# Summing squares over eight chunks: one strided reduction, or three folding adds

## The chip, the cores and the metric

The kernel runs on one core of one Trainium2 chip. The metric is the time on the device, in microseconds (us), as the median of several runs. Engines are named as in the profile: PE (TensorE), PEld (its weight loads), DVE (VectorE), ACT (ScalarE), POOL (GpSimd), SP (SyncE, which issues most of the transfers).

## What is computed

A small vision transformer layer over 64 images of 3 x 112 x 112. Each 16 x 16 patch, with four copies of the image shifted by one pixel, gives one token; 49 tokens an image, 3136 in all. Only the first step is touched by the change: the layer norm over the 3840 values of a patch and its projection to 192.

```
t  = patches of [x, x shifted left, right, up, down]       # (tokens, 3840)
mu, var = mean(t), var(t)
h  = ((t - mu) * rsqrt(var + 1e-5) * gamma + beta) @ W + b   # (tokens, 192)
h  = h + attention(layernorm(h))       # 12 heads of 16
h  = h + experts(layernorm(h))         # top 1 of 8, 192 -> 768 -> 192
```

## The kernel before

It works in three stages. In the block stage the tokens are embedded, 128 at a time: 25 blocks. Then come 32 pairs of images for the attention, and after the routing 32 tiles of 128 rows for the experts. All data is float32.

A block's input is `x_mem[ring]`, 121 partitions x 8 chunks x 128 tokens, in a ring of four: the distinct pixels of a patch are spread over partitions and chunks. Since a pixel occurs up to five times in the shifted copies, the weights are folded beforehand (`weff`), and pixels with one multiplicity share a row. For block b:

- SP loads `x_mem` (L393), after `tok_mm` and `sq_done` of block b-4.
- ACT squares it into `sq[par]` (L733), a pair of buffers of 121 x 8 x 128.
- DVE sums the squares over the eight chunks into `sqr[par]`, 121 x 128 (`sum_squares`, L977).
- PE multiplies the chunks with `weff` (L511) into one of four banks, then multiplies `sqr` with a column of weights (L514), which gives each token its mean square. Both end in `tok_mm`. Behind that it transposes the normalised block b-3 (L520).
- DVE copies mean and mean square from the bank to `tok_st` (L1040, L1041).
- POOL makes of them the inverse deviation, in three instructions of one element a partition: `tok_m` (L875), `tok_var` (L877), `tok_rs` (L879, a power).
- DVE scales the bank and adds the bias, giving `hb` (L1050), takes its statistics `bn` (L1017) and `mv` (L1020). SP stores `hb` (L398).
- POOL makes the next inverse deviation of `mv`: `ve` (L869) and `rs` (L871, a power). DVE then gives `xn` (L1058), the normalised block.

Each engine runs its own loop over the blocks, unrolled by four, and keeps to others only by semaphores. The order within one round i is written out by hand. DVE: `tok_st` of block i-1, the sum of squares of block i+1, `xn` of block i-2, then `hb`, `bn` and `mv` of block i-1. POOL: `tok_m`, `tok_var`, `tok_rs` of block i-1, then `ve` and `rs` of block i-1. PE: block i, then the transpose of block i-3. A first sum, of block 0, stands ahead of the loop, where the weights are prepared.

The body of the loop on DVE is

```
if b := block(-1):
    token_statistics(b)
if (b := block(1)) and not is_first(b):
    sum_squares(b)
if b := block(-2):
    first_norm(b)
if b := block(-1):
    embed(b)
```

Of the kernel before, what the change touches and what calls it, by code (L numbers as in the profile page):

```python
# [12 lines left out]
AX = mybir.AxisListType.X  # L13
# [102 lines left out]
def at_least(eng, sem, value):  # L116

    if not isinstance(value, int) or value > 0:
        eng.wait_ge(sem, value)
# [66 lines left out]
def build(nc, consts, xcol, wtok, gamma_beta, tok_b, wqkv, bqkv, wproj, bproj, wrouter, brouter, w1, b1, w2, b2, out):  # L186
    assert PAIRS % 4 == 0 and TILES % 4 == 0
    with ExitStack() as ctx:
        def sb(name, shape, dt=F32):
            return ctx.enter_context(nc.sbuf_tensor(name, shape, dt))  # L190
# [4 lines left out]
        def sem(name):  # L195
            return ctx.enter_context(nc.semaphore(name))
# [27 lines left out]
        sq = [sb(f"sq{i}", [KROWS, CHUNKS, 128]) for i in range(2)]  # L224
        sqr = [sb(f"sqr{i}", [KROWS, 128]) for i in range(2)]
# [104 lines left out]
        hb_out = [sem(f"hb_out{i}") for i in range(2)]  # L330
        h0_in = [sem(f"h0_in{i}") for i in range(4)]
        xp_done = sem("xp_done")
        sq_done, sqr_done, tok_mm = sem("sq_done"), sem("sqr_done"), sem("tok_mm")
        st_done, m2_done, var_done, tok_rstd, hb_done = (
            sem("st_done"), sem("m2_done"), sem("var_done"), sem("tok_rstd"), sem("hb_done"))
# [603 lines left out]
        def _(dve):  # L939
# [34 lines left out]
            def sum_squares(b):  # L974
                dve.wait_ge(sq_done, b.n + 1)
                at_least(dve, tok_mm, b.n - 1)
                dve.tensor_reduce(sqr[b.par][:, :], sq[b.par][:].rearrange("k c t -> k t c"), AX, ALU.add).then_inc(sqr_done, 1)  # L977

            sum_squares(FIRST_BLOCK)
            dve.wait_ge(c1_mm, 1)  # L980
            dve.tensor_scalar(c1[:], c1_ps[:, 0:DIM], cst[:, C_MEAN], None, ALU.mult).then_inc(c1_sb, 1)
# [79 lines left out]
            def block_body(block):  # L1061
# [8 lines that stand above are left out]
# [250 lines left out]
```

## Time and profile before

| | before |
|---|---|
| median of 3 runs | 526.59 us (524.75 to 529.83) |
| the profiled execution | 528.96 us |
| its span | 527.1 us |
| PE, PEld busy | 474.3 us (90%), 413.6 us (78%) |
| DVE busy | 311.9 us (59%) |
| ACT, POOL busy | 177.2 us (34%), 276.3 us (52%) |

The busy shares are means over three stages with different limits, so they don't say what bounds the stage with the sum in it. PE's records include time in which a matmul is only in the pipe. A record of a DVE or POOL instruction contains time in which the instruction has been sent off and waits for something inside the engine; a wait for a semaphore lies ahead of the record and shows as idle time.

### The profile page before, as it was taken

To read this page: it belongs to the slowest core of one execution; us is meant where nothing else is said; L and a number is where in the kernel's file an instruction comes from. 1 tells how busy PE (TensorE), PEld (TensorE's weight loads), DVE (VectorE), ACT (ScalarE), POOL (GpSimd) and SP (SyncE) were. 2 spreads that over 40 slices of the span, in tenths; PEclk is the share of its full clock that TensorE was granted. 3 is DMA by queue.
4 is the path that set the end of the run, shared out by engine and by line. 5 is a ranking of instruction groups with operands and counts; after the bars stand their busy time and mean duration, and the time that the engine had idled before them with its cause. 6 is when DMAs were issued, how large, how long until landed. Compare 5 with 4: busy or idle time off the path is not lost.

```text
span 527.1 us, 14415 instructions
## 1 busy us (share of the span) xinstructions
PE 474.3 (90%) x4442; PEld 413.6 (78%) x4443; DVE 311.9 (59%) x859; ACT 177.2 (34%) x414; POOL 276.3 (52%) x525
## 2 busy tenths in 40 slices
PE   5899999988999999999999995139999999999993
PEld 3699988876777777777777774029999999999993
DVE  7899999968778787877777786951111111111111
ACT  2343333324444444444444443012222222222220
POOL 0034444467777777777777772450544445445432
PEclk9899999989999999999999998558999999999998
DMA  8945555422121212122111211313556565665650
GB/s 220 275 142 182 190 170 175 144 87 75 51 64 57 60 56 64 53 65 56 57 57 57 59 47 34 91 46 106 145 184 192 140 187 150 179 201 172 172 138 5
DMA packets 29114, 60.70 MB, mean 115 GB/s; under 512 B 4585, under 2 KB 19721, under 8 KB 29085
## 3 DMA queue, kind: packets, MB, share of 16 engines
q1 hardware_dynamic: 25354, 51.41, 32.9%
q0 software_dynamic: 3584, 8.71, 6.4%
q8 instruction: 15, 0.25, 0.2%
q10 hardware_dynamic: 146, 0.22, 0.2%
q14 instruction: 15, 0.11, 0.1%
HBM read 50.69 MB, written 10.37 MB: 116 GB/s over the span
## 4 chain that ended last, share of the span: by engine, by line
PE 67%; DVE 11%; issue 10%; POOL 5%; DMA 4%; SPq 1%; ACT 0%; POOLq 0%; DVEq 0%
PE pt_ps L699 11%; PE s_ps L688 8%; PE qk_ps L543 8%; PE s_ps L569 6%; PE v_ps L558 6%; PE o_ps L602 5%; PE pt_ps L580 4%; PE qk_ps L688 4%; PE v_ps L688 4%; PE o_ps L594 3%; DVE sqr L977 2%; PE t_ps L520 2%; DMA w_sb<-wtok 2%; PE t_ps L610 2%; DVE bn L1017 2%
## 5 line engine op out<-in xcount | busy, mean ns | idle before, releaser
L1216 DVE TENSOR_TENSOR yb<-pt_ps,b_sb 128x192 f32<-128x192 f32 x32 | 11.4, 358 | 128.2 <-PE pt_ps L699 128.2
L856 POOL TENSOR_TENSOR km<-qk,cst 96x294 f32<-96x294 f32 x128 | 83.7, 682 | 6.6 <-PE s_ps L569 5.9
L699 PE MATMUL pt_ps<-w_sb,hT 128*128 x384 | 68.0, 328 | 1.9 <-ACT hT L822 1.0
L699 PEld LDWEIGHTS pt_ps<-w_sb,hT 128*128 128x128 f32 x384 | 61.6, 190 | 3.2 <-issue 3.2
L863 POOL TENSOR_TENSOR pr<-ex,rden 128x294 f32<-128x294 f32 x64 | 43.3, 678 | 27.1 <-DVE rden L1000 27.1
L543 PE MATMUL qk_ps<-xp,wqkv_sb 97*96 97x98 f32 (+1 forms) x512 | 50.6, 251 | 1.9 <-ACT xp L749 1.9
L977 DVE TENSOR_REDUCE sqr<-sq 121x128 f32<-121x1024 f32 x25 | 48.5, 1942 | 0.5 <-ACT sq L733 0.5
L688 PE MATMUL s_ps<-gT,x_mem 96*128 96x128 f32 (+1 forms) x384 | 48.1, 284 | 0.5 <-ACT gT L828 0.5
L543 PEld LDWEIGHTS qk_ps<-xp,wqkv_sb 97*96 97x96 f32 (+1 forms) x512 | 46.4, 164 | 2.4 <-ACT xp L749 1.4
L688 PEld LDWEIGHTS s_ps<-gT,x_mem 96*128 96x128 f32 (+1 forms) x384 | 47.4, 199 | 0.9 <-ACT gT L828 0.9
L924 POOL DMA_INDIRECT out<-res,s_at x32 | 32.4, 1012 | 29.5 <-POOL s_at L921 29.5
L913 POOL DMA_INDIRECT g<-token_rows,g_at x32 | 31.9, 995 | 26.5 <-POOL g_at L910 26.5
L869 POOL TENSOR_TENSOR ve<-mv,cst 128x1 f32<-128x1 f32 x57 | 10.8, 190 | 64.5 <-DVE mv L1020 64.5
L733 ACT ACTIVATE sq<-x_mem 121x1024 f32<-121x1024 f32 x25 | 26.3, 1057 | 42.5 <-DMA x_mem<-xcol 41.4
L773 ACT COPY prT<-pt_ps 128x384 f32<-128x384 f32 x64 | 27.6, 482 | 37.0 <-PE pt_ps L580 36.9
L569 PE MATMUL s_ps<-km,qk 96*64 96x294 f32 x256 | 38.8, 424 | 0.0
L511 PE MATMUL pt_ps<-weff,x_mem 121*128 121x193 f32 x208 | 37.9, 335 | 0.4 <-issue 0.4
L989 DVE TENSOR_REDUCE smx<-s_ps 128x6 f32<-128x294 f32 x64 | 29.3, 458 | 14.9 <-PE s_ps L569 14.9
L766 ACT COPY qk<-qk_ps 96x392 f32<-96x392 f32 x32 | 15.5, 484 | 66.8 <-PE qk_ps L543 66.8
L558 PE MATMUL v_ps<-wqkv_sb,xp 97*64 97x96 f32 (+1 forms) x512 | 36.0, 262 | 0.7 <-DVE hb L1050 0.7
L511 PEld LDWEIGHTS pt_ps<-weff,x_mem 121*128 121x128 f32 x208 | 34.8, 194 | 2.1 <-issue 1.2
L822 ACT ACTIVATE hT<-s_ps 128x384 f32<-128x384 f32 x32 | 15.7, 490 | 61.6 <-PE s_ps L688 61.6
(161 smaller groups left out, 902.3 us busy)
## 6 DMA issues: line engine op xcount, KB each, us to landing
x_mem<-w SPq DMA_DIRECT2D x32, 576.0 KB
x_mem<-xcol SPq DMA_DIRECT2D x25, 512.0 KB, 3.3
token_rows<-row SPq DMA_DIRECT2D x64, 73.5 KB
w_sb<-w SPq DMA_DIRECT2D x32, 144.0 KB, 2.2
w_sb<-wtok SPq DMA_DIRECT2D x8, 336.0 KB, 7.0
h<-token_h SPq DMA_DIRECT2D x64, 36.8 KB
token_h<-hb SPq DMA_DIRECT2D x24, 96.0 KB, 1.6
w_sb<-wtok SPq DMA_DIRECT2D x8, 96.0 KB, 5.7
```

Of the source, the lines that this page charges most:

```text
L511: pe.matmul(y[:, 0:DIM + 1], xt[b.ring][:, c, :], weff[:, c, :], start=(c == 0), stop=(c == CHUNKS - 1))
L543: mm = pe.matmul(qk_ps[0:HALF, m * PAIR_TOKENS:(m + 1) * PAIR_TOKENS], wqkv_sb[0:kr, k, m * HALF:(m + 1) * HALF], xp[p.par][0:kr, k, 0:PAI ...
L558: mm = pe.matmul(v_ps[odd * SLOT:(odd + 1) * SLOT, a * HALF:(a + 1) * HALF], xp[p.par][0:kr, k, a * SEQ:a * SEQ + SLOT], wqkv_sb[0:kr, k, ...
L569: mm = pe.matmul(s_ps[gr][a * SLOT:(a + 1) * SLOT, 0:HG * SEQ], qk[p.par][:, 2 * gr, a * SEQ:a * SEQ + SLOT], km[:, gr, a].rearrange("k h ...
L688: mm = pe.matmul(h_ps[t.par][hb][:, i * TILE:(i + 1) * TILE], w1s[t.par][0:kr, k, f * 128:(f + 1) * 128], gT[0:kr, k, :], start=(k == 0), ...
L699: mm = pe.matmul(out_ps[t.par][:, 0:DIM], hT[t.par][:, f, :], w2_sb[:, bass.ds(e, 1), f, :].rearrange("p e d -> p (e d)"), start=(f == 0), ...
L856: last = pool.tensor_tensor(km[:, gr, a], k, heads, ALU.mult)
L863: pool.tensor_tensor(pr[:, gr * HG:(gr + 1) * HG, 0:SEQ], ex[:, gr], rden[:, gr].unsqueeze(2).to_broadcast([128, HG, SEQ]), ALU.mult)\
L913: pool.indirect_dma_start(g[t.ring][:, :], None, rows_dram[:, :], bass.IndirectOffsetOnAxis(ap=g_at[t.ring][:, 0:1], axis=0))\
L924: pool.indirect_dma_start(out_rows, bass.IndirectOffsetOnAxis(ap=s_at[t.par][:, 0:1], axis=0), res[t.par][:, :], None, bounds_check=TOKENS ...
L977: dve.tensor_reduce(sqr[b.par][:, :], sq[b.par][:].rearrange("k c t -> k t c"), AX, ALU.add).then_inc(sqr_done, 1)
L989: dve.tensor_reduce(smx[:, gr], v, AX, ALU.max).then_inc(smax, 1)
```

## The change

The reduction reads each token's eight squares with a stride of 128 elements. In its place come three additions: chunks 4 to 7 are added onto chunks 0 to 3 in place (512 elements a partition), of these the upper two onto the lower two (256), and the last addition writes `sqr` (128). Each of the first two raises a new semaphore, `fold_done`, for which DVE itself waits before the next. What ACT and PE wait for is as before.

```
--- before.py
+++ after.py
@@ -330,6 +330,7 @@
         xp_done = sem("xp_done")
+        fold_done = sem("fold_done")
@@ -974,7 +975,12 @@
             def sum_squares(b):
                 dve.wait_ge(sq_done, b.n + 1)
                 at_least(dve, tok_mm, b.n - 1)
-                dve.tensor_reduce(sqr[b.par][:, :], sq[b.par][:].rearrange("k c t -> k t c"), AX, ALU.add).then_inc(sqr_done, 1)
+                x = sq[b.par]
+                dve.tensor_tensor(x[:, 0:4], x[:, 0:4], x[:, 4:8], ALU.add).then_inc(fold_done, 1)
+                dve.wait_ge(fold_done, 2 * b.n + 1)
+                dve.tensor_tensor(x[:, 0:2], x[:, 0:2], x[:, 2:4], ALU.add).then_inc(fold_done, 1)
+                dve.wait_ge(fold_done, 2 * b.n + 2)
+                dve.tensor_tensor(sqr[b.par][:], x[:, 0], x[:, 1], ALU.add).then_inc(sqr_done, 1)
```

## Rows read from the trace of the kernel before

**Rows 1.** The page: the chain that ended last, shares of the span by line.

```profile
PE pt_ps L699 11%; PE s_ps L688 8%; PE qk_ps L543 8%; PE s_ps L569 6%; PE v_ps L558 6%; PE o_ps L602 5%; PE pt_ps L580 4%; PE qk_ps L688 4%; PE v_ps L688 4%; PE o_ps L594 3%; DVE sqr L977 2%; PE t_ps L520 2%; DMA w_sb<-wtok 2%; PE t_ps L610
```

**Rows 2.** Windows: stretch, length, PE, PEld, DVE, ACT, POOL busy, clock, DMA share, GB/s.

```profile
60.00:80.00 20.00, 19.17 (x115) 17.08 (x113) 18.70 (x39) 7.88 (x12) 9.53 (x29) 1.00 0.57 185
```

**Rows 3.** Timeline, DVE and POOL in one block: start, length (us), engine, line, operation.

```profile
59.37 0.18 DVE L1020 BATCH_NORM_AGGREGATE mv<-bn 128x2 f32<-128x6 f32 x1 [0.16 <-DVE bn L1017]
59.48 0.16 DVE L1040 COPY tok_st<-pt_ps 128x1 f32<-128x1 f32 x1
59.63 0.19 POOL L869 TENSOR_TENSOR ve<-mv,cst 128x1 f32<-128x1 f32 x1 [1.88 <-DVE mv L1020]
...
59.69 1.95 DVE L977 TENSOR_REDUCE sqr<-sq 121x128 f32<-121x1024 f32 x1
59.90 0.55 POOL L871 TENSOR_TENSOR rs<-ve,cst 128x1 f32<-128x1 f32 x1
...
60.41 0.19 POOL L875 TENSOR_TENSOR tok_m<-tok_st 128x1 f32<-128x1 f32 x1
...
60.95 0.55 POOL L879 TENSOR_TENSOR tok_rs<-tok_var,cst 128x1 f32<-128x1 f32 x1
...
61.55 0.38 DVE L1058 TENSOR_SCALAR xn<-hb,mv,rs 128x192 f32<-128x192 f32 x1
...
61.84 0.42 DVE L1050 SCALAR_TENSOR_TENSOR hb<-pt_ps,tok_rs,c 128x192 f32<-128x192 f32 x1
...
62.29 0.36 DVE L1017 BATCH_NORM_STATS2 bn<-hb 128x6 f32<-128x192 f32 x1
...
62.81 0.18 DVE L1020 BATCH_NORM_AGGREGATE mv<-bn 128x2 f32<-128x6 f32 x1 [0.16 <-DVE bn L1017]
```

**Rows 4.** Timeline: the first and the last of the long run of sums.

```profile
32.17 1.93 DVE L977 TENSOR_REDUCE sqr<-sq 121x128 f32<-121x1024 f32 x1
...
104.25 1.91 DVE L977 TENSOR_REDUCE sqr<-sq 121x128 f32<-121x1024 f32 x1
```

**Rows 5.** Timeline, PE's weight loads.

```profile
43.68 2.60 PEld L511 LDWEIGHTS v_ps<-weff,x_mem 121*128 121x128 f32 x16
...
46.68 2.60 PEld L511 LDWEIGHTS o_ps<-weff,x_mem 121*128 121x128 f32 x16
...
61.69 0.30 PEld L514 LDWEIGHTS o_ps<-cst,sqr 121*128 121x128 f32 x2 [0.39 <-DVE sqr L977]
```

**Rows 6.** Timeline, where hb waits for tok_rs.

```profile
111.49 0.55 POOL L879 TENSOR_TENSOR tok_rs<-tok_var,cst 128x1 f32<-128x1 f32 x1
...
112.08 0.42 DVE L1050 SCALAR_TENSOR_TENSOR hb<-o_ps,tok_rs,c 128x192 f32<-128x192 f32 x1 [2.26 <-POOL tok_rs L879]
```

**Rows 7.** DVE additions and comparisons with two SBUF inputs: min/median/max ns.

```profile
L984 DVE TENSOR_TENSOR weff<-weff,c x8: 352/354/358, 23.8 to 25.6; 121x192 f32<-121x192 f32 x8
...
L1176 DVE TENSOR_TENSOR tile_oh<-r_div,iota_b x1: 1225/1225/1225, 335.9 to 335.9; 128x1024 bf16<-128x1024 bf16 x1
```

**Rows 8.** DVE and POOL at once, in the routing stage: timeline, and POOL's line.

```profile
337.05 1.22 DVE L1180 TENSOR_TENSOR slot_oh<-r_mod,iota_b 128x1024 bf16<-128x1024 bf16 x1
...
337.21 1.54 POOL L374 TENSOR_TENSOR tile_v<-tile_oh,vals 128x256 bf16<-128x256 bf16 x1 [11.58 <-DVE tile_oh L1176]
...
338.18 1.64 DVE L1180 TENSOR_TENSOR slot_oh<-r_mod,iota_b 128x1024 bf16<-128x1024 bf16 x1
...
L374 POOL TENSOR_TENSOR tile_v<-tile_oh,vals x8: 615/1076/1601, 337.2 to 345.1; 128x256 bf16<-128x256 bf16 x8
```

**Rows 9.** Timeline, xn beside POOL's multiplications.

```profile
124.78 1.32 POOL L863 TENSOR_TENSOR pr<-ex,rden 128x294 f32<-128x294 f32 x2
...
124.91 1.31 DVE L1058 TENSOR_SCALAR xn<-hb,mv,rs 128x192 f32<-128x192 f32 x1
```

**Rows 10.** Timeline, a small POOL copy amid DVE operations.

```profile
349.72 1.42 DVE L374 TENSOR_TENSOR tile_v<-tile_oh,vals 128x256 bf16<-128x256 bf16 x4
349.99 0.19 POOL L910 COPY g_at<-gather_at 128x1 uint32<-128x1 uint32 x1
```

## The prediction

> **What bounds the kernel now.** I read the page's chain that ended last first. Over the whole span it is mostly PE, and the changed line, the strided sum of squares, is on it with 2% [rows 1]. So the change can only matter in the block stage, where that sum runs. The window view of that stage shows DVE busy 18.70 us of 20 and PE 19.17 of 20, at a granted clock of 1.00 [rows 2]: either could be the bound. The timeline of one block tells which [rows 3]. On DVE the order is: mv of the last block, two tiny tok_st operations, the sum (1.95 us), xn, hb, bn, mv again, with no idle time except 0.16 us before mv. That is DVE's own round. The last two reductions of the long run of equal rounds start at 32.17 and 104.25 us, with 21 rounds between them (numbers 4 to 25 of the 25) [rows 4]: 72.08 / 21 = 3.43 us a round. A round without a loop branch takes 3.36 (59.69 to 63.05); where the loop turns it is longer, hence the mean.
>
> PE is not the bound: its weight loads for one block start 3.00 us after those of the block before, and when it has caught up it waits for the sum (0.39 us at 61.69) [rows 5]. What it loses where its loop turns I allow with 0.1, an estimate from DVE's rounds, whose mean is 0.07 above a round without a turn: 3.1 us at most.
>
> The third candidate is POOL, only 9.5 us busy in 20 [rows 2], but it is a latency chain: after mv come ve, rs, tok_m, tok_var, tok_rs, each waiting for the one before or queued behind it, and hb needs tok_rs. In [rows 3] mv ends at 59.37 + 0.18 = 59.55; tok_rs ends at 60.95 + 0.55 = 61.50. Where hb really waits for tok_rs it starts 0.04 us after it ends [rows 6], so hb could start at 61.54, 1.99 us after mv ended. It starts at 61.84. From hb's start to the end of the next mv (62.81 + 0.18 = 62.99) is 1.15 us. The loop through POOL is therefore 1.99 + 1.15 = 3.14 us long, hidden behind DVE's 3.43 by only 0.29 us. That small cover is the heart of the case.
>
> **The change, part by part.** Removed: one reduction of 1.95 us a block. It reads with a stride of 128 elements and takes (1.95 - 0.15) / 1024 = 1.76 ns an element, the 0.15 being the price of the one-element tok_st beside it [rows 3].
>
> Added: three adds with both inputs in SBUF, of 512, 256 and 128 elements. Two rows of that kind, 192 elements in 0.354 us and 1024 in 1.225 [rows 7], give (1.225 - 0.354) / 832 = 1.047 ns an element. (The second is of a narrower type; the nearest row to the adds is the first, and the second gives the slope only.) The adds come to 0.354 + 320 x 1.047 = 0.689, 0.354 + 64 x 1.047 = 0.421 and 0.354 - 64 x 1.047 = 0.287, together 1.40 us. Between them stand two waits on a semaphore of the engine itself. The same pattern, hb then bn, costs 62.29 - 61.84 - 0.42 = 0.03 us; bn then mv, with an extra semaphore step, costs 0.16 [rows 3]. So 1.46 us, at most 1.72. I take 1.46: the wait values are prepared while the add in front runs. Taken alone, the saving on DVE is 0.49 us (at least 0.23) a block. Behind the waiting adds on DVE stand xn, hb, bn and mv; for hb PE's bank and the store wait, for mv POOL waits.
>
> What of it reaches the end: DVE's round would be 3.43 - 0.49 = 2.94, below the POOL loop of 3.14 and PE's 3.1. If nothing else changed, the round would be 3.14 and the gain 0.29 x 21 = 6.1 us. The first three sums are free either way: PE's start-up work sets the pace there, so I cost them at nothing (if that cover were gone, 3 x 0.49 = 1.5 us of gain). Input transfers stay hidden: the DMA engines are busy 0.57 of the time now [rows 2], and would be 0.57 x 3.43 / 3.14 = 0.62.
>
> **The added cost.** The new adds read two SBUF tensors each, the old reduction one. The trace of before has one place where such adds meet POOL's two-input instructions [rows 8]. A DVE slot_oh add takes 1.22 us alone; the next, dispatched at 338.18 while POOL works, 1.64. The POOL instruction begins at 337.21 and takes 1.54 us, its median is 1.076 and its minimum 0.615. The numbers fit strict turns: POOL starts really when the add stops at about 338.18 (0.09 before its record ends) and then needs 0.57 (to 338.75); the next add starts when POOL is done and then needs its 1.1. The same is seen the other way: xn, 0.38 us alone [rows 3], took 1.31 when it met two POOL multiplications, and ended just after them [rows 9]. POOL's small chain runs in just the 1.95 us after mv in which the sum runs [rows 3]: the reduction let it pass, the adds may not.
>
> The Trainium skill says the same of the cause: by "SBUF — State Buffer", section "SBUF: two separate sides", VectorE and GpSimd share one pair of ports, taken as an exclusive lock for a whole instruction, by a VectorE operation with two SBUF inputs too when the GpSimd one reads SBUF. By that rule the adds hold up POOL's chain and the sum is the loss worked out next; without it, it is the gain of 6.1 us above. For large POOL operations the trace agrees, with a POOL median of 1.076 us against a minimum of 0.615 [rows 8].
>
> How long the chain becomes (time from the end of mv). ve starts at 0.08 and passes. The first add starts at 0.14, as the reduction does now, and holds till about 0.14 + 0.69 - 0.08 = 0.75. rs would start at 0.35 and waits till 0.75: 0.40 us late. The second and third adds (to about 1.25 and 1.6) meet tok_m or tok_var, and xn meets tok_rs. If rs holds the way only for a moment, those brushes add 0.1; that is a delay of 0.5, or 0.4 with luck. If it holds it for all its 0.55 us, the second add starts only at about 1.25 and keeps tok_m, due 0.51 us after rs at 1.26, waiting for its 0.27 us of reading, to 1.52; xn then holds up tok_rs by some 0.15: 0.40 + 0.26 + 0.15 = 0.8 in all. Between 0.40 and 0.80 I take 0.60. The loop is 3.14 + 0.60 = 3.74 us, DVE waits before hb, and PE has 0.6 us to spare. The cost is (3.74 - 3.43) x 21 = 6.5 us. The ends: 3.54 gives +2.3 us, 3.94 gives +10.7.
>
> What speaks against it: the POOL operations here have one element a partition. A one-element POOL copy at 349.99, in the middle of a run of DVE two-input operations, took 0.19 us, no more than the small POOL operations of [rows 3] take, which meet nothing [rows 10]. But that run holds four operations in 1.42 us, 0.355 or less each, so one of them begins by 350.08, within 0.09 us of the copy's start, and the copy may only have slipped in between two. The lower end of the delay is zero: nothing here could make POOL's chain shorter.
>
> **The rivals.**
> Rival 1, the other side: one-element POOL operations are not held up. Then the round is 3.14 and the time falls by 6.1 us, 1.2%. For it: the copy [rows 10]. Against it: the large ones in [rows 8, 9] and that the adds fall right on rs. It decides at a delay of 0.29 us: below it the change gains.
> Rival 2, only a brush: the delay is 0.3 to 0.5 us and the small gain of cover is spent: 0 to +4 us, no change that can be measured.
> Rival 3, adds and POOL operations strictly in series, the whole 1.46 us added to the chain: 3.14 + 1.46 = 4.60, or +24.6 us. Against it: three adds can block at most three times, and POOL's chain outlasts them.
> Rival 4, the adds cost what the reduction did (1.72 us and more): with no delay on POOL, 3.43 - 0.23 = 3.20 a round, -4.8 us.
> A lower TensorE clock from PE's longer gaps is left aside: it is 1.00 in this stage [rows 2].
>
> **How the numbers follow.** The profiled execution took 528.96 us (span 527.1), the median of the runs is 526.59. The sum on its own time is 528.96 + 6.5 = 535.5; 2.4 less against the median, 533.1. Chances: delay of 0.4 to 0.8 us (528.9 to 537.3) 0.65, of which the part above +1% is 0.47; rival 1 (520.5) 0.18; rival 2 0.10; rival 4 0.04; rival 3 or worse 0.03. The range, 520 to 537.5, takes in rival 1, as both signs are open; the forecast's own is 528.9 to 537.3. About 1% (5.3 us) is what a measurement of this kernel can tell from no change. Faster by over 1%: 0.15 (most of rival 1 and a little of 4); slower by over 1%: 0.50; within: 0.35.
>
> **What would show it.** In the changed profile: the three adds near 0.69, 0.42 and 0.29 us, or up to 0.5 longer if POOL holds them up; rs and tok_m with records well above 0.55 and 0.19 in the block stage, which is the delay itself; DVE idle before hb, released by tok_rs, 0.1 to 0.8 us each; the 21 rounds at 3.5 to 3.9 us; nothing changed after the block stage. I am wrong if rs stays at 0.55 and rounds shrink to 3.14 (rival 1), or if rounds stay set by DVE with no idle before hb.

## The result and the profile after

The changed kernel takes 540.3 us (median of 6 runs, 536.63 to 543.3), the kernel before 529.24 us beside it (6 runs); the ratio is 1.0231, with a 95% interval of 1.018 to 1.0282. The medians lie 11.1 us apart: the change costs a little over 2%. The profiled execution took 539.8 us, its span is 538.0. The executions of one kernel here differ by several us (after the change 536.63 at a mean granted clock of 0.961, 543.3 at 0.945; the profiled one of `e3_fold_short_chain` below took 530.38 us, its others 521.06 to 522.41), so block-stage times are compared inside the traces.

The page's chain by line, beside [rows 1]:

```profile
PE pt_ps L700 10%; PE qk_ps L544 8%; PE s_ps L689 7%; PE s_ps L570 6%; PE v_ps L559 5%; PE o_ps L603 5%; PE pt_ps L581 4%; DMA g<-token_rows,g_at 4%; PE qk_ps L689 3%; PE v_ps L689 3%; PE o_ps L595 3%; POOL rs L872 3%; POOL tok_rs L880 3%; POOL ve L870 2%; PE t_ps L521 2%
```

The sum of squares has left the chain; POOL's small operations have come into it. One round of the block stage, timeline of DVE and POOL after the change, to be laid beside [rows 3]:

```profile
62.07 0.18 DVE L1026 BATCH_NORM_AGGREGATE mv<-bn 128x2 f32<-128x6 f32 x1 [0.16 <-DVE bn L1023]
62.17 0.12 DVE L1046 COPY tok_st<-pt_ps 128x1 f32<-128x1 f32 x1
...
62.32 0.69 DVE L979 TENSOR_TENSOR sq<-sq 121x512 f32<-121x512 f32 x1
62.33 0.73 POOL L870 TENSOR_TENSOR ve<-mv,cst 128x1 f32<-128x1 f32 x1 [1.38 <-DVE mv L1026]
...
63.05 0.42 DVE L981 TENSOR_TENSOR sq<-sq 121x256 f32<-121x256 f32 x1
63.14 0.74 POOL L872 TENSOR_TENSOR rs<-ve,cst 128x1 f32<-128x1 f32 x1
63.50 0.29 DVE L983 TENSOR_TENSOR sqr<-sq 121x128 f32<-121x128 f32 x1
...
63.85 0.19 POOL L876 TENSOR_TENSOR tok_m<-tok_st 128x1 f32<-128x1 f32 x1
63.98 0.38 DVE L1064 TENSOR_SCALAR xn<-hb,mv,rs 128x192 f32<-128x192 f32 x1 [0.19 <-POOL rs L872]
64.11 0.29 POOL L878 TENSOR_TENSOR tok_var<-tok_st,tok_m 128x1 f32<-128x1 f32 x1
...
64.49 0.55 POOL L880 TENSOR_TENSOR tok_rs<-tok_var,cst 128x1 f32<-128x1 f32 x1
...
65.07 0.42 DVE L1056 SCALAR_TENSOR_TENSOR hb<-pt_ps,tok_rs,c 128x192 f32<-128x192 f32 x1 [0.71 <-POOL tok_rs L880]
```

DVE is done with the sum at 63.79, 1.54 us after mv ended (62.25), where the reduction needed 2.09. It then stands idle for 0.71 us before hb. POOL's records have grown: ve 0.73 us in place of 0.19, rs 0.74 in place of 0.55, tok_var 0.29 in place of 0.19. That is 0.54 + 0.19 + 0.10 = 0.83 us, and hb starts 65.07 - 62.25 = 2.82 us after mv, where it could have started after 1.99 before: the whole difference. With the 1.15 us from hb to the next mv this plain round is 3.97 us.

ve ends at 63.06, just after the first add's record (63.01); rs ends 0.41 us after the second add's (63.47), so it began its 0.55 us about 0.14 before that end. Counted back in the same way, ve began its 0.19 us 0.14 before the end of the first add. Both began to work when the add beside them was about over.

Over the stage, from the lines of ve, the first add and the last two adds (ns, min/median/max), and from the view of waits:

```profile
L870 POOL TENSOR_TENSOR ve<-mv,cst x22: 189/726/733, 31.3 to 113.3; 128x1 f32<-128x1 f32 x22
...
L979 DVE TENSOR_TENSOR sq<-sq x25: 680/692/694, 21.3 to 113.3; 121x512 f32<-121x512 f32 x25
...
L981 DVE TENSOR_TENSOR sq<-sq x25: 424/425/426, 22.0 to 114.0; 121x256 f32<-121x256 f32 x25
...
L983 DVE TENSOR_TENSOR sqr<-sq x25: 291/292/294, 22.5 to 114.5; 121x128 f32<-121x128 f32 x25
...
DVE hb L1056 <- POOL tok_rs L880: 13.1, 23, 0.8
```

The adds cost what they were priced at and are never held up; POOL is. hb waits for tok_rs in 23 blocks, 13.1 us in all.

ve's minimum of 189 ns has a meaning. In 16 of the 22 rounds ve is held and takes 0.67 to 0.73 us. In the other 6 the adds start 0.08 us or more after ve, mostly where DVE's loop turns; ve passes and a later POOL operation is held. Timeline after the change, such a round:

```profile
58.55 0.19 POOL L870 TENSOR_TENSOR ve<-mv,cst 128x1 f32<-128x1 f32 x1 [1.27 <-DVE mv L1026]
58.81 0.55 POOL L872 TENSOR_TENSOR rs<-ve,cst 128x1 f32<-128x1 f32 x1
...
59.07 0.69 DVE L979 TENSOR_TENSOR sq<-sq 121x512 f32<-121x512 f32 x1
59.33 0.48 POOL L876 TENSOR_TENSOR tok_m<-tok_st 128x1 f32<-128x1 f32 x1
```

tok_m takes 0.48 us in place of 0.19. rs, in progress 0.26 us before the add, is neither lengthened by it nor lengthens it. These six rounds take 3.52 to 3.79 us, the others 3.82 to 4.10.

The window view, beside [rows 2]:

```profile
60.00:80.00 20.00, 17.33 (x102) 15.58 (x102) 14.89 (x48) 6.56 (x10) 12.18 (x26) 1.00 0.55 166
```

DVE fell from 18.70 to 14.89 us of 20, and PE from 19.17 to 17.33: both have room, at the same clock. POOL rose from 9.53 to 12.18 without a single instruction more.

Where the 10.9 us of span went: from the first hb (30.76 before, 30.06 after) to the 23rd (106.36 and 115.92) the mean round is 75.60 / 22 = 3.44 us before and 85.86 / 22 = 3.90 after. The block stage starts 0.7 us earlier and ends 9.56 later. The last 1.3 us come behind it: 0.7 between the 23rd hb and the first `row` add of the attention, where TensorE's clock was below full in both (0.85 from 100 to 110 us before, 0.72 from 110 to 120 after), and 0.5 behind the last one.

### The profile page after: what moved, and what is told of

It is laid out like the page before. It is cut to its first block, busy times and chain, and to the rows that moved or that the text cites. A ratio compares the mean times of both kernels' runs of the same rounds, so it can differ in the third digit from the quotient of the medians.

```text
span 538.0 us, 14493 instructions
## 1 busy us (share of the span) xinstructions
PE 477.0 (89%) x4442; PEld 415.4 (77%) x4443; DVE 302.4 (56%) x909; ACT 177.0 (33%) x414; POOL 292.8 (54%) x525
## 4 chain that ended last, share of the span: by engine, by line
PE 64%; POOL 13%; issue 8%; DVE 7%; DMA 5%; SPq 1%; POOLq 1%; DVEq 0%; ACT 0%
PE pt_ps L700 10%; PE qk_ps L544 8%; PE s_ps L689 7%; PE s_ps L570 6%; PE v_ps L559 5%; PE o_ps L603 5%; PE pt_ps L581 4%; DMA g<-token_rows,g_at 4%; PE qk_ps L689 3%; PE v_ps L689 3%; PE o_ps L595 3%; POOL rs L872 3%; POOL tok_rs L880 3%; POOL ve L870 2%; PE t_ps L521 2%
## 5 line engine op out<-in xcount | busy, mean ns | idle before, releaser
L870 POOL TENSOR_TENSOR ve<-mv,cst 128x1 f32<-128x1 f32 x57 | 19.2, 338 | 58.1 <-DVE mv L1026 58.1
L512 PE MATMUL pt_ps<-weff,x_mem 121*128 121x193 f32 x208 | 39.3, 344 | 0.7 <-issue 0.7
L512 PEld LDWEIGHTS pt_ps<-weff,x_mem 121*128 121x128 f32 x208 | 36.1, 201 | 2.6 <-issue 2.6
L872 POOL TENSOR_TENSOR rs<-ve,cst 128x1 f32<-128x1 f32 x57 | 35.3, 619 | 4.5
```

The source lines that it names most:

```text
L512: pe.matmul(y[:, 0:DIM + 1], xt[b.ring][:, c, :], weff[:, c, :], start=(c == 0), stop=(c == CHUNKS - 1))
L870: pool.tensor_tensor(ve[:], mv[:, 1:2], cst[:, C_EPS], ALU.add).then_inc(ve_sem, 1)
L872: pool.tensor_tensor(rs[:], ve[:], cst[:, C_POWER], ALU.pow).then_inc(done, 1)
```

## The experiments

Each ratio is to executions of the kernel before on the same chip. The round is the mean over 22 rounds, from the start of the first hb to that of the 23rd (us from the span's start) in the profiled execution.

| kernel | first hb, 23rd hb | round, us | ratio to before (95%) |
|---|---|---|---|
| before | 30.76, 106.36 | 3.44 | 1 |
| after the change | 30.06, 115.92 | 3.90 | 1.0231 (1.018 to 1.0282) |
| `e1_one_input` | 28.08, 99.28 | 3.24 | 0.990 (0.984 to 0.9959) |
| `e2_act_turns` | 30.71, 101.50 | 3.22 | 0.9896 (0.9865 to 0.9928) |
| `e3_fold_short_chain` | 28.36, 100.21 | 3.27 | 0.990 (0.9841 to 0.9959) |
| `e4_before_short_chain` | 31.35, 111.61 | 3.65 | 1.004 (1.000 to 1.008) |
| `e5_turns_short_chain` | 28.72, 94.39 | 2.99 | 0.983 (0.9769 to 0.9892) |
| `e6_add_in_halves` | 28.63, 107.01 | 3.56 | 1.0158 (1.0093 to 1.0223) |
| `e7_add_then_reduce` | 28.27, 108.33 | 3.64 | 1.0152 (1.0073 to 1.0231) |
| `e8_adds_later` | 27.93, 107.03 | 3.60 | 1.0224 (1.015 to 1.0299) |
| `e9_adds_a_little_later` | 33.92, 114.94 | 3.68 | 1.012 (1.0034 to 1.0206) |
| `e10_dead_add` | 29.18, 104.11 | 3.41 | 1.0027 (0.998 to 1.0073) |
| `e11_dead_one_input` | 29.93, 100.60 | 3.21 | 0.9875 (0.9806 to 0.9944) |

### The adds' length and waits, without their second input

```
-dve.tensor_tensor(x[:, 0:4], x[:, 0:4], x[:, 4:8], ALU.add)
+dve.tensor_reduce(flat[:, 0:128], flat[:, 0:512].rearrange("k (t c) -> k t c", c=4), AX, ALU.add)
 # likewise 256 elements for the second step and 128 for the third; same waits
 # and a constant of 4.0 in place of LN_EPS; the sum of squares is left out
```

> The three adds become three reductions over contiguous elements with ONE input in SBUF: 512, 256 and 128 elements, with the same two waits between them. The sums they give are not the sum of squares (that part of the computation is changed, and a larger constant is added to the mean square in place of epsilon). Theory A (only an operation with two SBUF inputs holds up POOL): the three take about 0.69, 0.42 and 0.29 us as the adds do, every POOL record in the block stage is back at 0.19 and 0.55 us, the round is set by the loop through POOL at 3.14 us (3.43 before, 3.90 after), and the time is about 6 us below the kernel before, ratio 0.988. Theory B (the extra instructions and semaphore waits on DVE are what costs): POOL's records may be short, but the round stays near 3.9 us and the ratio near 1.023. Theory C (any busy DVE operation in SBUF holds up POOL): records and round as after the change.

Timeline of `e1_one_input`, the first operation and ve:

```profile
62.04 0.69 DVE L980 TENSOR_REDUCE sq<-sq 121x128 f32<-121x512 f32 x1
62.05 0.19 POOL L870 TENSOR_TENSOR ve<-mv,cst 128x1 f32<-128x1 f32 x1 [1.36 <-DVE mv L1027]
```

The same length, the same position to 0.01 us, and ve passes in 0.19. 13 of the 22 rounds are 3.14 or 3.15 us, the length that the prediction gave for a POOL loop left alone; the others are longer, most where a loop turns, hence 3.24. The ratio is 0.990. The waits and the number of DVE instructions are cleared (theory B), and so is a reduction's reading of SBUF (theory C).

### The disputed cost by itself: one dead operation, two inputs or one

Both start from `e2_act_turns` (below), whose round is set by POOL's loop, and add one operation of 256 elements whose result nobody reads.

```
 # e10_dead_add
+dve.tensor_tensor(dead[b.par][:], flat[:, 0:256], flat[:, 256:512], ALU.add)
 # e11_dead_one_input
+dve.tensor_reduce(dead[b.par][:], flat[:, 0:256].rearrange("k (t c) -> k t c", c=1), AX, ALU.add)
```

> The kernel e2_act_turns (contiguous reduction, round 3.22 us, set by the loop through POOL) with one add of 256 elements put ahead of the reduction, two SBUF inputs, whose result nobody reads. DVE has room for its 0.35 to 0.42 us: its own round becomes 2.71 + 0.38 = 3.1 us. Theory A: ve meets it and its record grows from 0.19 to about 0.45 us, the round to 3.45 to 3.5 us, 5 to 6 us more than e2_act_turns, about the time of the kernel before, ratio 0.998 to 1.002. Theory B (POOL isn't held up, DVE's length decides): round 3.22 to 3.3 us, ratio 0.990.

> As e10_dead_add, but the unused operation of 256 elements has one SBUF input (a reduction over groups of one). Same length on DVE. Theory A: ve stays at 0.19 us, the round at 3.22 to 3.3 us, ratio 0.990 to 0.993. If e10_dead_add and this one are alike, the number of inputs isn't what matters.

Timeline of `e10_dead_add`:

```profile
60.82 0.43 DVE L979 TENSOR_TENSOR dead<-sq 121x256 f32<-121x256 f32 x1
60.83 0.46 POOL L870 TENSOR_TENSOR ve<-mv,cst 128x1 f32<-128x1 f32 x1 [1.26 <-DVE mv L1023]
```

and of `e11_dead_one_input`:

```profile
60.16 0.42 DVE L979 TENSOR_REDUCE dead<-sq 121x256 f32<-121x256 f32 x1
60.18 0.19 POOL L870 TENSOR_TENSOR ve<-mv,cst 128x1 f32<-128x1 f32 x1 [1.26 <-DVE mv L1023]
```

Two DVE operations of equal length at the same place: the one with two inputs in SBUF holds ve for 0.27 us, the other not at all. Rounds 3.41 and 3.21, times 530.68 and 522.9 us. The rounds account for 22 x 0.194 = 4.3 us of the 7.8; the profiled execution of `e10_dead_add` also shows TensorE's clock at 0.66 in one 10 us window of the attention stage, which the other does not have.

An addition and a reduction differ in kind too, not only in their inputs. The attention stage has DVE additions with one input in PSUM. Timeline after the change:

```profile
145.28 0.46 DVE L998 TENSOR_TENSOR ss<-s_ps,smx 128x294 f32<-128x294 f32 x1
145.38 0.68 POOL L857 TENSOR_TENSOR km<-qk,cst 96x294 f32<-96x294 f32 x1 [1.26 <-PE s_ps L570]
```

km starts 0.10 us into ss and takes 0.68 us, its median over 128 (672/678/702 ns). smx has only six elements a partition; but beside the `row` additions, whose inputs are 192 elements in SBUF and 192 in PSUM, pr doesn't grow either (670/679/682 ns), though there POOL starts first. So it isn't the kind of operation: with both inputs in SBUF POOL is held, with one of them in PSUM it isn't. One operation with a single large SBUF input does hold POOL, though: beside xn (hb, and mv and rs as one-element columns) tok_rs takes 0.64 us in place of 0.55 in `e2_act_turns`. The runs don't show what sets xn apart from the reductions.

### How long POOL is held: until the add it met ends

```
 # e6_add_in_halves: the first add as two, without a wait between
+dve.tensor_tensor(x[:, 0:2], x[:, 0:2], x[:, 4:6], ALU.add)
+dve.tensor_tensor(x[:, 2:4], x[:, 2:4], x[:, 6:8], ALU.add).then_inc(fold_done, 1)
 # e7_add_then_reduce: the first add as it is, then one reduction over four chunks
+dve.tensor_reduce(sqr[b.par][:, :], x[:, 0:4].rearrange("k c t -> k t c"), AX, ALU.add)
```

> Kernel after the change, but the first add of 512 elements is made as two adds of 256 that follow each other without a wait: four adds in place of three. Theory A (POOL waits for the end of the add that it met, not for the whole group): ve's record falls from 0.73 to about 0.45 us, POOL slips in between the halves, the chain ends some 0.25 us earlier, round about 3.65 us, ratio about 1.01. Rival (POOL gets in only when DVE has nothing more ready): ve stays at 0.73 or rises to 0.8, round 3.9 or a little more, ratio 1.023 to 1.03.

> One add of 512 elements (chunks 4 to 7 onto 0 to 3), then one strided reduction over the four chunks left: one operation with two SBUF inputs in place of three. Theory A: ve meets the add (0.73 us), all POOL records after it are at their own length; the reduction takes 512 x 1.76 + 0.15 = 1.05 us; the loop through POOL is 3.14 + 0.54 = 3.68 us, ratio about 1.010. Rival (all three adds weigh on POOL alike, by their number or by the waits between them): a third of the loss is left, round about 3.4 us, ratio about 1.000 to 1.003.

With halves, ve takes 0.41 us at the median and at most 0.47, and the round is 3.56 us, with four adds shorter than with three: POOL gets in between two adds that follow each other without a gap. With one add and a reduction only ve is held, as this timeline of `e7_add_then_reduce` shows:

```profile
62.12 0.69 DVE L979 TENSOR_TENSOR sq<-sq 121x512 f32<-121x512 f32 x1
62.12 0.73 POOL L870 TENSOR_TENSOR ve<-mv,cst 128x1 f32<-128x1 f32 x1 [1.26 <-DVE mv L1024]
62.84 1.05 DVE L981 TENSOR_REDUCE sqr<-sq 121x128 f32<-121x512 f32 x1
62.94 0.55 POOL L872 TENSOR_TENSOR rs<-ve,cst 128x1 f32<-128x1 f32 x1
63.45 0.20 POOL L876 TENSOR_TENSOR tok_m<-tok_st 128x1 f32<-128x1 f32 x1
```

rs and tok_m run beside the reduction at their own length. 3.64 us was expected as 3.68. Both rounds fit theory A; both ratios (1.0158, 1.0152) are some 0.5% above what I had given, more than the rounds make. For `e6_add_in_halves` part of it is TensorE's clock: two executions took 537 us at a mean granted clock of 0.94, the profiled one 531.05 at 0.954.

### Where the adds stand

```
+dve.tensor_copy(spare[0][:], y[:, DIM:DIM + 1])   # e8 and e9
+dve.tensor_copy(spare[1][:], y[:, DIM:DIM + 1])   # e8 only
 dve.tensor_copy(tok_st[:, 0:1], y[:, DIM:DIM + 1])
```

> Kernel after the change with two more one-element DVE copies ahead of tok_st, so that the adds start some 0.1 us later after mv and ve no longer meets the first of them. Theory A (a POOL operation waits only for an add that is already running when it starts to read): ve's record is back at 0.19 us, rs now meets the first add and takes about 1.0 us, the round falls from 3.90 to 3.65 to 3.8 us although DVE has more to do, ratio 1.010 to 1.018 in place of 1.023. Rival (the delay is the whole work of the adds, wherever they stand): the round stays at 3.90 us or grows by the copies' 0.1, ratio 1.023 to 1.027.

Timeline of `e8_adds_later`:

```profile
65.36 0.19 POOL L871 TENSOR_TENSOR ve<-mv,cst 128x1 f32<-128x1 f32 x1 [1.36 <-DVE mv L1027]
...
65.44 0.68 DVE L980 TENSOR_TENSOR sq<-sq 121x512 f32<-121x512 f32 x1
65.63 0.90 POOL L873 TENSOR_TENSOR rs<-ve,cst 128x1 f32<-128x1 f32 x1
```

Two useless copies on DVE make the round 0.31 us shorter: ve, now 0.08 us ahead of the add, passes, and rs takes the hit with 0.90 us. The round was a little better than expected (3.60). The total was not: 1.0224. The stage ended 8.9 us earlier than with the change as made (2.1 of them because its first hb came earlier), at nearly the time of the kernel before, and 9 us were lost again in the attention. Windows of `e8_adds_later` there, and of the kernel before:

```profile
128.00:132.00 4.00, 3.03 (x52) 2.06 (x48) 3.20 (x9) 1.88 (x6) 2.43 (x5) 1.00 0.24 64
132.00:136.00 4.00, 3.15 (x22) 3.02 (x20) 2.70 (x10) 1.05 (x4) 2.94 (x6) 0.69 0.32 93
136.00:140.00 4.00, 4.00 (x20) 2.43 (x19) 1.35 (x4) 0.48 (x1) 0.30 (x1) 0.50 0.00 0
...
148.00:152.00 4.00, 4.00 (x19) 2.43 (x19) 1.54 (x3) 0.48 (x1) 1.38 (x3) 0.50 0.00 0
152.00:156.00 4.00, 4.00 (x53) 3.08 (x51) 2.35 (x7) 2.61 (x7) 2.66 (x5) 0.75 0.25 67
```

```profile
128.00:132.00 4.00, 2.62 (x42) 2.11 (x41) 3.65 (x12) 1.86 (x6) 3.60 (x7) 1.00 0.29 77
136.00:140.00 4.00, 4.00 (x64) 3.51 (x59) 3.39 (x11) 2.06 (x7) 3.07 (x5) 1.00 0.32 93
```

From about 134 to 154 us TensorE was granted 0.50, its lower level of 1.2 GHz, with some 20 matmul records in 4 us in place of 40 to 60. The time from the first to the last `row` add of the attention is 206.8 us here, against 197.5 before and 197.6 after the change. To see if that comes with the position of the adds, one copy was taken out again:

> Kernel after the change with one more one-element DVE copy ahead of tok_st (e8_adds_later has two). In e8_adds_later the round fell to 3.60 us as theory A says, but TensorE then ran 16 us of the attention stage at a granted clock of 0.50, and the total did not fall. Here the adds start some 0.04 us after ve in place of 0.01 before it. Theory A: ve's records are at 0.19 us, the round is 3.6 to 3.7 us, the block stage ends 5 to 7 us before that of the changed kernel. If the low clock is an accident of where the block stage hands over to the attention, this kernel need not have it: then the total is 533 to 535 us; if it has it, 539 to 541.

The profiled execution has no such stretch (attention 197.6 us). The stage shows both behaviours of ve. Timeline of `e9_adds_a_little_later`:

```profile
38.95 0.74 POOL L871 TENSOR_TENSOR ve<-mv,cst 128x1 f32<-128x1 f32 x1 [1.27 <-DVE mv L1027]
38.96 0.68 DVE L980 TENSOR_TENSOR sq<-sq 121x512 f32<-121x512 f32 x1
...
65.19 0.19 POOL L871 TENSOR_TENSOR ve<-mv,cst 128x1 f32<-128x1 f32 x1 [1.38 <-DVE mv L1027]
65.20 0.71 DVE L980 TENSOR_TENSOR sq<-sq 121x512 f32<-121x512 f32 x1
```

At the same distance of 0.01 us ve loses in the one round and wins in the other, where the add's record is 0.03 us longer. The four rounds with the loss are 4.0 us, the other eighteen 3.5 to 3.8. The stage ended only 1.0 us before that of the change as made, not 5 to 7: its first hb came 3.9 us later (33.92 against 30.06), as TensorE's clock in the start-up was 0.50 and 0.63 in the windows from 24 to 28 and 28 to 32 us, against 0.79 and 1.00 after the change. The total, 538.1 us with runs from 532.32 to 539.43, fits neither of my two cases; it lies across them.

### A shorter chain on POOL

```
 # DVE makes the token's variance; POOL keeps ve, rs and tok_rs
+dve.tensor_scalar(tok_st[:, 0:1], y[:, DIM:DIM + 1], -1.0, None, ALU.mult)
 ...
+dve.wait_ge(m2_done, b.n + 1)
+dve.scalar_tensor_tensor(out=tok_var[:], in0=y[:, DIM:DIM + 1], scalar=tok_st[:, 0:1], in1=tok_st[:, 1:2], op0=ALU.mult, op1=ALU.add)
```

> Kernel after the change, but the token variance is made on DVE (one more small DVE operation with one input in PSUM, behind a wait), so that POOL's chain is ve, rs and tok_rs: three operations in place of five. Theory A (the round is POOL's chain plus what the adds hold it up): the loop loses tok_m and tok_var, 0.54 us undisturbed; ve still takes 0.73 and rs 0.74, so the round falls from 3.90 to 3.4 to 3.5 us and the time comes back to that of before, ratio 0.995 to 1.005. Theory B (DVE's waits and instruction count set the round): one more wait on DVE makes it longer, above 3.9 us, ratio above 1.023.

> Kernel before, with the token variance made on DVE, so that POOL's chain is three operations. It gives the price of the edit itself beside e3_fold_short_chain. The loop through POOL shrinks to 2.6 us but DVE's own round, which binds here, grows by the added operation behind its wait, some 0.2 us: round 3.6 us, 0.2 x 21 = 4 us more, ratio 1.005 to 1.010. If POOL's chain bound in the kernel before, the time would fall instead.

With the adds, the shorter chain is worth 0.64 us a round, more than expected (3.27, not 3.4 to 3.5), and the kernel is 1% faster than the one before, where I had expected the same time. I had left out that the added DVE operation also pushes the adds behind ve, which `e8_adds_later` prices at 0.31 us a round by itself; the 0.64 is for both. Timeline of `e3_fold_short_chain`:

```profile
62.64 0.19 POOL L870 TENSOR_TENSOR ve<-mv,cst 128x1 f32<-128x1 f32 x1 [1.36 <-DVE mv L1022]
62.71 0.22 DVE L1045 SCALAR_TENSOR_TENSOR tok_var<-o_ps,tok_st 128x1 f32<-128x1 f32 x1
62.87 0.69 DVE L975 TENSOR_TENSOR sq<-sq 121x512 f32<-121x512 f32 x1
62.91 1.06 POOL L872 TENSOR_TENSOR rs<-ve,cst 128x1 f32<-128x1 f32 x1
```

Without the adds the same edit makes the round 0.21 us longer (3.65; the ratio, 1.004, is just below what was expected), as DVE's own work binds there. So in the kernel before DVE set the round and in the changed one POOL's chain did: the same edit has opposite signs.

### What the fold was after, without a second input

```
-act.activation(sq[b.par][:], xt[b.ring], ACT.Square)
+act.activation(sq[b.par][:].rearrange("k t c -> k c t"), xt[b.ring], ACT.Square)
-dve.tensor_reduce(sqr[b.par][:, :], sq[b.par][:].rearrange("k c t -> k t c"), AX, ALU.add)
+dve.tensor_reduce(sqr[b.par][:, :], sq[b.par][:], AX, ALU.add)   # sq is now 128 x 8
```

> Kernel before, but ACT writes the squares token by token (stride 8 elements) and DVE's one reduction reads its 1024 elements contiguously. Theory A (one input, so POOL is left alone; the stride made the reduction dear): the reduction takes 1024 x 1.047 + 0.15 = 1.22 us in place of 1.94, DVE's own round falls to 2.71 us, the loop through POOL binds at 3.14, time 6 us below before, ratio 0.988, POOL's records at 0.19 and 0.55 us. Rival: the stride is not what made it dear, the reduction stays at 1.9 us and nothing changes (ratio 1.00). Second rival: ACT's strided writing costs more than it gives: its 1.06 us would have to grow by over 1.5 us to matter, as it is busy 7.9 of 20 us.

> The contiguous reduction of e2_act_turns together with the short POOL chain: loop through POOL 2.6 us, DVE's own round 2.7 + 0.2 = 2.9 us, so that PE's 3.0 to 3.1 us should set the round. Time about 7 to 8 us below before, ratio 0.985 to 0.988, and 1 to 2 us below e2_act_turns. If the round stays at 3.2 us as in e2_act_turns, something other than POOL's chain held it there.

Timeline of `e2_act_turns`:

```profile
60.88 1.22 DVE L977 TENSOR_REDUCE sqr<-sq 121x128 f32<-121x1024 f32 x1
60.90 0.19 POOL L869 TENSOR_TENSOR ve<-mv,cst 128x1 f32<-128x1 f32 x1 [1.27 <-DVE mv L1020]
...
61.17 2.08 ACT L733 ACTIVATE sq<-x_mem 121x1024 f32<-121x1024 f32 x1 [0.34 <-DMA x_mem<-xcol]
```

One contiguous reduction takes 1.22 us, less than the three adds with their gaps, and leaves ve and rs alone. The price of the stride went to ACT, 2.08 us in place of 1.06; ACT has the room, at 7.88 us busy of 20 [rows 2]. The ratio is 0.9896. With the short POOL chain added, the round is 2.99 us, at PE's 3.00 of [rows 5], and the ratio 0.983: this version beats both kernels.

## Why the prediction was wrong

The forecast was 533.1 us, slower by 6.5; measured are 540.3, slower by 11.1. The way was right, the size little more than half, and the time lies above the range.

- **What bounds the stage.** Right: the hidden loop through POOL took over. Its undisturbed length of 3.14 us is what `e1_one_input` shows in 13 of its 22 rounds and `e11_dead_one_input` in 9.
- **The adds' price.** Right: 0.69, 0.42 and 0.29 us as worked out. DVE has 0.71 us to spare before hb.
- **The step that failed: "ve starts at 0.08 and passes."** It was built on one round, where the reduction starts 0.14 us after mv ends [rows 3]. In the changed kernel's plain rounds the adds start at 0.07 (62.32 against 62.25) and ve at 0.08: ve is the operation that is held, 0.54 us, and rs is held again by the second add, 0.19, where I had let rs alone meet the first add with 0.40. `e8_adds_later` restores the order that I assumed, and gives 3.60 us a round. The order was a matter of hundredths of a microsecond and should have been a case of its own in the sum. The trace of before had it: the prediction itself has the next sum at 63.05 and mv's end at 62.99, and in the round after that one the reduction starts 0.07 us after mv's end (66.35), ve 0.09. Timeline before:

```profile
66.17 0.18 DVE L1020 BATCH_NORM_AGGREGATE mv<-bn 128x2 f32<-128x6 f32 x1 [0.16 <-DVE bn L1017]
...
66.42 1.95 DVE L977 TENSOR_REDUCE sqr<-sq 121x128 f32<-121x1024 f32 x1
66.44 0.19 POOL L869 TENSOR_TENSOR ve<-mv,cst 128x1 f32<-128x1 f32 x1 [1.50 <-DVE mv L1020]
```

- **The delay in all.** I took 0.60 us between 0.40 and 0.80, and set it on 3.14 for every round. Left alone, the rounds are 3.14 only where no loop turns; their mean is 3.22 (`e2_act_turns`), 0.08 that I had left out. The mean delay is 3.90 - 3.22 = 0.68, inside the bounds, but partly by luck. In a plain round it is 3.97 - 3.14 = 0.83, above them; and with the order that I had assumed the plain round of `e8_adds_later` is 3.50, a delay of 0.36, below them. What I had added for the later operations hardly came, and ve, which I had at nothing, made up for it. Both terms together, 0.08 + 0.08, turn the 0.31 us a round of the sum into 0.47; 22 rounds of it give 10.3 us, less 0.7 at the start.
- **POOL holding up the adds.** The dearer of my two models had rs keep the second add waiting. It doesn't: after the change no add's record exceeds its shortest by more than 0.014 us. That the delay came close to that model's has another reason, ve.
- **xn.** Right in kind: in the round shown it meets tok_var in place of tok_rs, for 0.10 us.
- **Rival 1** (one-element POOL operations pass) is refuted by `e10_dead_add` against `e11_dead_one_input`. The copy of [rows 10] may well have slipped in between two, as ve does in `e6_add_in_halves`. **Rival 3** (all in series) did not come: 3.90 is far below 4.60. **Rival 2 and rival 4** are out: the loss is clear, and the adds were as cheap as thought.
- **The rest of the miss.** 1.3 us come behind the stage, which I had at nothing; and the kernel before itself has a median of 529.24 over six runs, 2.65 above the one that the sum was laid on.

The Trainium skill, "SBUF — State Buffer", section "SBUF: two separate sides", has the shared pair of ports taken for a whole instruction by whoever starts first. `e10_dead_add` against `e11_dead_one_input` agrees for DVE's two-input operation; in the other direction, for one-element POOL operations, the runs show nearly nothing: 0.03 us in `e9_adds_a_little_later`, and none where rs had started 0.26 us before the add (0.69 us, after the change). There the measurement decides.

## What to carry to other kernels

Before a DVE operation gets a second SBUF input, look at what POOL does in that time, however small its operations: each waits for the end of the add that it meets, and in a latency chain the waits add up. Which operation is held can turn on hundredths of a microsecond, so look at several rounds, and price both orders. An idle-looking engine (9.5 us of 20) can be the next bound; measure its loop from end to end and compare it with the round, since the cover (0.3 us here) limits any gain. If a strided reduction is dear, changing who writes the layout can be better than splitting the sum: 0.9896 against 1.0231.

## What the runs showed of the hardware

- A one-element POOL operation that takes 0.19 us alone takes 0.73 beside an add of 512 elements and 0.46 beside one of 256. By its own length it starts its work about 0.14 us before the add's record ends. The adds it meets are not held up (680 to 694 ns for 512 elements, after the change), while in the routing stage the large POOL operations hold up DVE's from 1.22 to 1.64 us [rows 8].
- A float32 reduction of 1024 elements takes 1.22 us read contiguously and 1.94 with a stride of 128 elements. ACT's squaring takes 1.06 us written contiguously and 2.08 with a stride of 8. The Trainium skill, "VectorE: DVE Perf Modes", section "Rules for kernel authors", advises to consider restructuring a `tensor_reduce` on the hot path; here the runs agree for the layout (ratio 0.9896), and not for the three adds that took its place (1.0231).
- TensorE can lose far more than a change gives: `e8_adds_later` fell to a granted clock of 0.50 for about 20 us of the attention stage, 9 us lost. In the last window of 4 us ahead of the fall it was busy 3.03 us; in the kernel before it was busy only 2.62 us in the same window and kept its clock. `e9_adds_a_little_later`, with one small copy less, did not fall there. What sets it off was not settled.
